# Thirteen instead of twelve buffers for streamed weight rows in a gated attention and feed-forward layer on eight cores

## The chip, the cores and the metric

The kernel runs on all eight cores of one Trainium2 chip. Each core computes one of the eight batch elements; the cores exchange nothing. The metric is the device time in microseconds of the slowest core. An engine's instructions run in the order in which they are written: TensorE (PE) multiplies, ScalarE (ACT) and VectorE (DVE) work on what it leaves in PSUM, SyncE (SP) and GpSimd (POOL) start the transfers. Engines wait for one another through semaphores, all set by hand in this kernel.

## The reference, cut to what matters

```python
xn = layernorm(x)                                # x: 4096 x 1024 per core
s  = attention(xn)                               # causal, done before the stage of this case
h = silu(xn @ w1.T * w1_s) * (xn @ w2.T * w2_s)  # 4096 x 4096
h = gelu(h @ h1.T * h1_s)                        # 4096 x 4096, h1: 4096 x 4096
h = gelu(h @ h2.T * h2_s)                        # 4096 x 4096, h2: 4096 x 4096
g = silu(h @ w3.T * w3_s)                        # 4096 x 1024
out = x + s * g
```

The weights of the feed-forward part are -1, 0 or 1 in float32, with a float32 scale per output column.

## The kernel before, in words

Preparation, layer norm and attention take the first part of the program. The change is in the last one, the feed-forward part (from L762), which goes over eight tiles of 512 rows (`tk` from 0 to 7). Activations lie transposed in SBUF as `hA` and `hB`, 32 chunks of 128 hidden columns by 512 rows each. A tile has these stages:

- The first layer (`st1_consume`, PE at L947 and L956, products at L979 into `hA`). Its weights go through buffers of their own, `wb1` and `wb2`.
- The two square layers, `stage` 0 (`hA` to `hB`) and `stage` 1 (`hB` to `hA`), PE at L1133. Each goes over four groups `g` of 1024 output columns. A group holds all eight PSUM banks `ps8` (one for 128 output columns) and sums over 32 weight chunks. A chunk is 128 rows by 1024 columns, 256 KB in bf16.
- The last layer, PE at L1244, one group of 32 chunks of `w3`.

So there are nine groups in a row per tile, of 256 matmuls of 512 columns each. A group is written in nine blocks `b`, of four steps `t` each (the ninth has three). In step `t` banks `2k` and `2k+1` use chunk `t - k`, k from 0 to 3: the banks run staggered, two by two. Blocks 0 to 7 begin with a wait for all four of their chunks, `4b` to `4b+3`. Block 0 also waits for the activation functions of the group before to have emptied all eight banks. Block 8 needs no new chunk and has only the 12 matmuls of the banks that run behind.

The chunks lie in 12 buffers `wsm` (2 KB per partition each); chunk `c` goes into buffer `c % 12`. Each new group counts from chunk 0 again. In tiles 1 to 7 SP loads the chunks (L1104 and L1218) from bf16 copies in DRAM. Before each load it waits, at L69, for `wsm_free` of the buffer, the count that PE reaches at the end of the block in which the buffer's former chunk was used for the last time:

```python
for t in range(tlo, thi + 1):
    c = t - 3
    if 0 <= c <= 31:
        wsm_free[c % 12] = (P4, P4.n)
```

So chunk 24 is free at the end of block 6, chunks 25 to 28 at the end of block 7, and chunks 29 to 31 at the end of block 8, with the group's last matmul.

In tile 0 the copies don't exist yet. SP loads the float32 rows (L1060 for the square layers, 512 KB) into five buffers `swf3`, and each load waits for the scaling of the row four before. DVE scales them into `wsm` (L1079, L1195), after waiting for `wsm_free` and for the store of the buffer's former content. POOL stores the result to DRAM (L1091, L1207) for the later tiles. PE waits there for DVE.

In tiles 0 to 6 POOL loads, after the first layer, the next tile's `xnf3` and the next tile's first two groups of `wb` weights (L1006, L1020, L1024), while PE starts on the first square layer.

Of the kernel before, what the change touches and what calls it, by code (L numbers as in the profile page):

```python
# [13 lines left out]
ALU = mybir.AluOpType  # L14
AX = mybir.AxisListType

S = 4096
D = 1024
DQK = 128
# [52 lines left out]
def build_program(debug=False, ntiles=8):  # L72
# [43 lines left out]
    with es:  # L116
# [29 lines left out]
        Lws4 = [SM(f"Lws{i}") for i in range(12)]  # L146
        Lww = SM("Lww")
        Lxn = SM("Lxn")
        Lsxp = [SM("Lsxa"), SM("Lsxb")]
# [6 lines left out]
        Owsp = [SM(f"Ows{i}") for i in range(12)]  # L156

        block = es.enter_context(nc.Block())

# [602 lines left out]
        with esB, nc.named_scope("ph3_ffn"):  # L762
# [5 lines left out]
            wb2 = [esB.enter_context(nc.sbuf_tensor(f"wb2_{i}", [128, 4096], BF16))  # L768
                   for i in range(2)]
            wsm = [esB.enter_context(nc.sbuf_tensor(f"wsm{i}", [128, 1024], BF16))  # L770
                   for i in range(12)]
# [34 lines left out]
            for tk in range(ntiles):  # L806
# [225 lines left out]
                for stage, (wsrc, wsrcf, scv, hin, hout) in enumerate(  # L1032
                        [(h1b, h1t_d, h1s_d, hA, hB),
                         (h2b, h2t_d, h2s_d, hB, hA)]):
                    for g in range(4):
# [10 lines left out]
                        for b in range(9):  # L1046
                            tlo, thi = 4 * b, min(4 * b + 3, 34)
                            if b <= 7:
                                if tk == 0:
                                    base = len(st0_cast)  # L1050
                                    lf_cnt = []

                                    @block.sync
                                    def _(sync, wsrcf=wsrcf, g=g, b=b, base=base,
                                          lf=lf_cnt):
                                        for j, ic in enumerate(range(4 * b, 4 * b + 4)):
                                            idx = base + j
                                            if idx >= 4:
                                                _w(sync, V4, st0_cast[idx - 4])
                                            Lfp[idx % 5].dinc(sync.dma_start(  # L1060
                                                swf3[idx % 5][:, :],
                                                wsrcf[ic * 128:(ic + 1) * 128,
                                                      g * 1024:(g + 1) * 1024]))
                                            lf.append(Lfp[idx % 5].n)

                                    @block.vector
                                    def _(vector, g=g, b=b, base=base, lf=lf_cnt,
                                          lb_here=lb_here):
                                        _w(vector, Lb, lb_here)
                                        for j, ic in enumerate(range(4 * b, 4 * b + 4)):  # L1070
                                            idx = base + j
                                            _w(vector, Lfp[idx % 5], lf[j])
                                            h, n = wsm_free[ic % 12]
                                            if h is not None:
                                                _w(vector, h, n)
                                            if Owsp[ic % 12].n:
                                                _w(vector, Owsp[ic % 12],
                                                   Owsp[ic % 12].n)
                                            ins = vector.tensor_tensor(  # L1079
                                                wsm[ic % 12][:, :],  # L1080
                                                swf3[idx % 5][:, :],
                                                sbc1p[g % 2][:, :], ALU.mult)
                                            V4.inc(ins)
                                            st0_cast.append(V4.n)
                                    sbc_war2[g % 2] = (V4, V4.n)

                                    @block.gpsimd
                                    def _(gpsimd, wsrc=wsrc, g=g, b=b, base=base):
                                        for j, ic in enumerate(range(4 * b, 4 * b + 4)):
                                            _w(gpsimd, V4, st0_cast[base + j])  # L1090
                                            Owsp[ic % 12].dinc(gpsimd.dma_start(  # L1091
                                                wsrc[ic * 128:(ic + 1) * 128,
                                                     g * 1024:(g + 1) * 1024],
                                                wsm[ic % 12][:, :]))
                                    lw3_blk = [(V4, st0_cast[base + j])
                                               for j in range(4)]
                                else:
                                    @block.sync
                                    def _(sync, wsrc=wsrc, g=g, b=b):
                                        for ic in range(4 * b, 4 * b + 4):  # L1100
                                            h, n = wsm_free[ic % 12]
                                            if h is not None:
                                                _w(sync, h, n)
                                            Lws4[ic % 12].dinc(sync.dma_start(  # L1104
                                                wsm[ic % 12][:, :],
                                                wsrc[ic * 128:(ic + 1) * 128,
                                                     g * 1024:(g + 1) * 1024]))
                                    lw3_blk = [(Lws4[(4 * b + j) % 12],
                                                Lws4[(4 * b + j) % 12].n)
                                               for j in range(4)]  # L1110

                            @block.tensor
                            def _(tensor, stage=stage, g=g, b=b, hin=hin,
# [14 lines left out]
                                for t in range(tlo, thi + 1):  # L1128
                                    for o8 in range(8):
                                        c = t - (o8 // 2)  # L1130
                                        if c < 0 or c > 31:
                                            continue
                                        ins = tensor.matmul(  # L1133
                                            ps8[o8][:, :],
                                            wsm[c % 12][:, o8 * 128:(o8 + 1) * 128],
                                            hin[:, c * 512:(c + 1) * 512],
                                            start=(c == 0), stop=(c == 31))
                                        if c == 31:
# [26 lines left out]
                for b4 in range(9):  # L1165
                    tlo, thi = 4 * b4, min(4 * b4 + 3, 34)
                    if b4 <= 7:
                        if tk == 0:
# [15 lines left out]
                            def _(vector, b4=b4, base=base, lf=lf_cnt,  # L1184
                                  lb_here=lb_here):
                                _w(vector, Lb, lb_here)
                                for j, ic in enumerate(range(4 * b4, 4 * b4 + 4)):
                                    idx = base + j
                                    _w(vector, Lfp[idx % 5], lf[j])
                                    h, n = wsm_free[ic % 12]  # L1190
                                    if h is not None:
                                        _w(vector, h, n)
                                    if Owsp[ic % 12].n:
                                        _w(vector, Owsp[ic % 12], Owsp[ic % 12].n)
                                    ins = vector.tensor_tensor(  # L1195
                                        wsm[ic % 12][:, :],
                                        swf3[idx % 5][:, :], sbc1p[0][:, :],
                                        ALU.mult)
                                    V4.inc(ins)
# [4 lines left out]
                            def _(gpsimd, b4=b4, base=base):  # L1204
                                for j, ic in enumerate(range(4 * b4, 4 * b4 + 4)):
                                    _w(gpsimd, V4, st0_cast[base + j])
                                    Owsp[ic % 12].dinc(gpsimd.dma_start(  # L1207
                                        w3b[ic * 128:(ic + 1) * 128, :],
                                        wsm[ic % 12][:, :]))
                            lw4_blk = [(V4, st0_cast[base + j]) for j in range(4)]  # L1210
                        else:
                            @block.sync
                            def _(sync, tk=tk, b4=b4):
                                for ic in range(4 * b4, 4 * b4 + 4):
                                    h, n = wsm_free[ic % 12]
                                    if h is not None:
                                        _w(sync, h, n)
                                    Lws4[ic % 12].dinc(sync.dma_start(  # L1218
                                        wsm[ic % 12][:, :],
                                        w3b[ic * 128:(ic + 1) * 128, :]))  # L1220
                            lw4_blk = [(Lws4[(4 * b4 + j) % 12],
                                        Lws4[(4 * b4 + j) % 12].n) for j in range(4)]

                    @block.tensor
                    def _(tensor, tk=tk, b4=b4, tlo=tlo, thi=thi,
# [11 lines left out]
                        for t in range(tlo, thi + 1):  # L1237
                            for q in range(4):
                                for od in range(2):
                                    bank = q * 2 + od  # L1240
                                    ic = t - (bank // 2)
                                    if ic < 0 or ic > 31:
# [5 lines left out]
                                        wsm[ic % 12][:, od * 512:(od + 1) * 512],  # L1248
# [6 lines left out]
                    for t in range(tlo, thi + 1):  # L1255
                        c = t - 3
                        if 0 <= c <= 31:
                            wsm_free[c % 12] = (P4, P4.n)

                s4q = s4b1 + 96  # L1260
                gts_free0 = gts_free
# [157 lines left out]
```

How the kernel before makes its waits and increments, by code:

```python
def _w(eng, sem, val):  # L67
    if val > 0:
        eng.wait_ge(sem.h, val)
# [94 lines left out]
                @engf  # L164
                def _(eng, snap=snap):
                    for h, n in snap:
                        eng.wait_ge(h, n)
# [95 lines left out]
                @block.vector  # L263
                def _(vector):
                    vector.wait_ge(V0.h, V0.n)
                    ins = vector.memset(bvec_sb[0:1, 0:512], MASKVAL)
                    V0.inc(ins)
# [2 lines left out]
                @block.gpsimd  # L270
                def _(gpsimd):
                    _w(gpsimd, V0, v0_bvec)
                    Gp.dinc(gpsimd.dma_start(
                        bass.AP(bvd, 0, [[BLEN, 1], [1, BLEN]]),
                        bvec_sb[0:1, :]))
                    gpsimd.wait_ge(Gp.h, 16)
                    Gp.dinc(gpsimd.dma_start(
                        bass.AP(toepd, 0, [[128 * 512, 5], [512, 128], [1, 512]]),
                        bass.AP(bvd, 128, [[128, 5], [-1, 128], [1, 512]])))
                    gpsimd.wait_ge(Gp.h, 32)
                    for t in range(5):
                        Gp.dinc(gpsimd.dma_start(
                            toep5[:, t * 512:(t + 1) * 512], toepd[t, :, :]))
                    Gp.dinc(gpsimd.dma_start(
                        b31v[:, :], bass.AP(bvd, BLEN - 1, [[0, 128], [1, 1]])))
# [529 lines left out]
                        @engf  # L815
                        def _(eng, snap0=snap0):
                            for hh, nn in snap0:
                                eng.wait_ge(hh, nn)
```

## Time and profile before

| What | us |
|---|---|
| median of two timed runs, slowest core | 6887.86 (6880.34 to 6895.38) |
| the profiled execution's own time | 6881.5 |
| span of its slowest core (core 7) | 6880.0 |
| spans of all cores | 6837.2 to 6880.0 |
| PE busy on core 7 | 5613.4 (82%) |
| DVE, ACT, POOL busy | 1057.4, 742.3, 423.9 |

The profile is of one execution, on its slowest core. The span goes from the first to the last instruction, and 1.5 us of the execution's own time lie around it. Busy shares are means over parts of the program with different limits: the attention part, tile 0, in which weights come in float32 and go out again, and the seven tiles after it. So each part has to be looked at for itself. The granted clock is given as a share of full speed (2.4 GHz): 1.00 is the upper level and 0.50 the lower one (1.2 GHz).

### The profile page before, as it was taken

What the parts mean: (1) busy time and instruction counts of PE and PEld (TensorE: products, weight loads), DVE (VectorE), ACT (ScalarE), POOL (GpSimd) and SP (SyncE); (2) the same over time, 40 slices, a digit from 0 to 9 for tenths busy, and PEclk for the clock granted to TensorE, in tenths of its full rate; (3) what the DMA queues carried; (4) which work ended last, traced back from release to release, by engine and by line L of the source; (5) the groups of instructions that cost most, each with busy time, mean ns of one, the idle gap of its engine ahead of it and who ended that gap; (6) DMA issues with size and microseconds to landing.
All of it is one profiled execution on the core that took longest, in us unless ns stands there. A gap on an engine that the chain in (4) does not pass through costs nothing.

```text
span 6880.0 us, 66669 instructions; the slowest of 8 cores (6837.2 to 6880.0 us)
## 1 busy us (share of the span) xinstructions
PE 5613.4 (82%) x24662; PEld 2448.9 (36%) x24662; DVE 1057.4 (15%) x1241; ACT 742.3 (11%) x1082; POOL 423.9 (6%) x796
## 2 busy tenths in 40 slices
PE   0666565677778998999889988998999889989997
PEld 0222222223233443344334433443344334433443
DVE  4444324444430000000000001000100010001000
ACT  4222200000001000100110011001100110011000
POOL 0000013211111000100010001000100010000000
PEclk9877788888889999999999999999999999999998
DMA  4220048999975444544454445444544454444443
GB/s 138 98 80 31 20 133 245 303 284 290 289 255 155 140 131 150 159 141 130 145 161 134 140 147 159 131 142 144 165 131 144 148 159 130 143 148 131 130 144 122
DMA packets 525689, 1061.68 MB, mean 154 GB/s; under 512 B 65696, under 2 KB 152736, under 8 KB 523328
## 3 DMA queue, kind: packets, MB, share of 16 engines
q1 hardware_dynamic: 463200, 849.21, 41.8%
q0 software_dynamic: 62176, 208.20, 8.7%
q8 instruction: 208, 3.41, 0.2%
q14 instruction: 105, 0.86, 0.0%
HBM read 922.93 MB, written 135.53 MB: 154 GB/s over the span
## 4 chain that ended last, share of the span: by engine, by line
PE 66%; DMA 21%; DVE 5%; issue 4%; ACT 2%; SPq 1%; POOL 0%; DVEq 0%; ACTq 0%; POOLq 0%
PE ps L1133 44%; PE ps L1244 5%; PE ps L947 5%; PE ps L956 5%; DMA swf<-h2t 4%; DMA swf<-h1t 4%; PE pav L720 4%; DMA wsm<-h1b 3%; DMA wsm<-h2b 2%; DMA swf<-w1t 2%; DMA x_t<-x 2%; DMA xa<-x 2%; PE pv L548 1%; DVE wsm L1079 1%; DMA swf<-w3t 1%
## 5 line engine op out<-in xcount | busy, mean ns | idle before, releaser
L1133 PE MATMUL ps<-hA,wsm 128*128 128x512 bf16 x8192 | 1863.8, 391 | 235.2 <-DVE wsm L1079 101.0
L1133 PE MATMUL ps<-hB,wsm 128*128 128x512 bf16 x8192 | 1858.7, 391 | 209.3 <-DVE wsm L1079 87.6
L1133 PEld LDWEIGHTS ps<-hA,wsm 128*128 128x128 bf16 x8192 | 815.8, 100 | 1283.3 <-issue 383.6
L1133 PEld LDWEIGHTS ps<-hB,wsm 128*128 128x128 bf16 x8192 | 816.5, 100 | 1251.5 <-issue 346.9
L947 PE MATMUL ps<-xnf,wb 128*128 128x512 bf16 x2048 | 793.3, 387 | 304.5 <-DVE hA L979 250.4
L956 PE MATMUL ps<-xnf,wb 128*128 128x512 bf16 x2048 | 792.5, 387 | 0.0
L1289 DVE TENSOR_TENSOR cmb<-gts,s_t 128x1024 f32<-128x1024 f32 x32 | 39.2, 1225 | 3997.9 <-ACT gts L1349 3850.8
L1244 PE MATMUL ps<-wsm,hA 128*128 128x512 bf16 x2048 | 458.8, 388 | 40.0 <-DVE wsm L1195 14.7
L947 PEld LDWEIGHTS ps<-xnf,wb 128*128 128x128 bf16 x2048 | 203.6, 99 | 579.8 <-issue 354.1
L1079 DVE TENSOR_TENSOR wsm<-swf,sbc 128x1024 bf16<-128x1024 f32 x256 | 311.4, 1224 | 406.3 <-DMA swf<-h1t 187.5
L1333 ACT ACTIVATE hA<-ps 128x512 bf16<-128x512 f32 x256 | 135.6, 599 | 1932.4 <-PE ps L1133 1932.4
L1244 PEld LDWEIGHTS ps<-wsm,hA 128*128 128x128 bf16 x2048 | 203.0, 100 | 295.8 <-issue 66.1
L1333 ACT ACTIVATE hB<-ps 128x512 bf16<-128x512 f32 x256 | 133.8, 606 | 1462.4 <-PE ps L1133 1462.3
L956 PEld LDWEIGHTS ps<-xnf,wb 128*128 128x128 bf16 x2048 | 203.3, 99 | 244.6 <-issue 18.3
L979 DVE TENSOR_TENSOR hA<-tsil,ps 128x512 bf16<-128x512 f32 x256 | 172.2, 686 | 655.5 <-ACT tsil L1318 655.5
L1303 POOL DMA_DIRECT2D out<-s_t x32 | 17.2, 539 | 4054.9 <-DVE s_t L1294 4054.9
L720 PE MATMUL pav<-Vt,attst 128*128 128x512 bf16 x1152 | 260.4, 390 | 0.0
L1318 ACT ACTIVATE tsil<-ps 128x512 f32<-128x512 f32 x256 | 152.9, 597 | 952.5 <-PE ps L947 942.7
L482 PE MATMUL ptp<-sid,xn_tm 128*128 128x128 bf16 x256 | 28.4, 279 | 241.3 <-DVE xn_tm L469 241.3
L651 PE MATMUL psc<-Q,K 128*128 128x512 bf16 x144 | 76.5, 540 | 173.1 <-DVE t1w L675 129.3
L720 PEld LDWEIGHTS pav<-Vt,attst 128*128 128x128 bf16 x1152 | 115.3, 100 | 143.8 <-issue 14.7
L548 PE MATMUL pv<-wvb,xnf 128*128 128x512 bf16 x512 | 115.9, 386 | 2.4 <-DVE vtmp L563 2.4
(70 smaller groups left out, 1401.4 us busy)
## 6 DMA issues: line engine op xcount, KB each, us to landing
wsm<-h1b SPq DMA_DIRECT2D x896, 256.0 KB, 4.7
wsm<-h2b SPq DMA_DIRECT2D x896, 256.0 KB, 4.5
swf<-h1t SPq DMA_DIRECT2D x128, 512.0 KB, 9.6
swf<-h2t SPq DMA_DIRECT2D x128, 512.0 KB, 9.1
wsm<-w3b SPq DMA_DIRECT2D x224, 256.0 KB, 3.8
wb<-w1b SPq DMA_DIRECT2D x336, 128.0 KB, 3.6
wb<-w2b SPq DMA_DIRECT2D x336, 128.0 KB, 3.7
xa<-x SPq DMA_DIRECT2D x64, 512.0 KB, 3.4
```

The source lines that it names most:

```text
L548: ins = tensor.matmul(pv[gi % 2][:, :], xnf[t8 % 2][:, ic * 512 + sub * 128: ic * 512 + (sub + 1) * 128], wvb[:, ic * 1024 + oc2 * 512: ic ...
L651: ins = tensor.matmul(psc[par][:, :], K[:, Jc * 128:(Jc + 1) * 128], Q[:, I * 512:(I + 1) * 512], start=True, stop=True)
L720: ins = tensor.matmul(pav[bank][:, :], attst[I % 2][:, Jc * 512 + q * 128: Jc * 512 + (q + 1) * 128], Vt[:, Jc * 1024 + dv * 512: Jc * 102 ...
L947: ins = tensor.matmul(ps8[o4][:, :], wb1[g % 2][:, ic * 512 + o4 * 128: ic * 512 + (o4 + 1) * 128], xnf3[:, ic * 512:(ic + 1) * 512], star ...
L956: ins = tensor.matmul(ps8[4 + o4][:, :], wb2[g % 2][:, ic * 512 + o4 * 128: ic * 512 + (o4 + 1) * 128], xnf3[:, ic * 512:(ic + 1) * 512], ...
L979: ins = vector.tensor_tensor(hA[:, oc * 512:(oc + 1) * 512], tsil[o4][:, :], ps8[4 + o4][:, :], ALU.mult)
L1079: ins = vector.tensor_tensor(wsm[ic % 12][:, :], swf3[idx % 5][:, :], sbc1p[g % 2][:, :], ALU.mult)
L1133: ins = tensor.matmul(ps8[o8][:, :], wsm[c % 12][:, o8 * 128:(o8 + 1) * 128], hin[:, c * 512:(c + 1) * 512], start=(c == 0), stop=(c == 31))
L1244: ins = tensor.matmul(ps8[bank][:, :], hA[:, ic * 512 + q * 128: ic * 512 + (q + 1) * 128], wsm[ic % 12][:, od * 512:(od + 1) * 512], star ...
L1289: ins = vector.tensor_tensor(cmb[:, :], gts4[:, q * 1024:(q + 1) * 1024], s_t[q % 2][:, :], ALU.mult)
L1318: ins = scalar.activation(tsil[o4][:, :], ps8[o4][:, :], AF.Silu)
L1333: ins = scalar.activation(hout[:, oc * 512:(oc + 1) * 512], ps8[o8][:, :], AF.Gelu)
```

## The change

The number of `wsm` buffers, with their semaphores for loads and stores, becomes a name, `NWSM`, and its value is 13 instead of 12. Every index `% 12` becomes `% NWSM`. Nothing is added to or taken from any engine's list of instructions; a chunk's buffer, and with it what the load or the scaling waits for, is what changes. The new line near the top makes each later line number one higher. The core of the diff:

```diff
+NWSM = 13
...
-            wsm_free = [(None, 0)] * 12
+            wsm_free = [(None, 0)] * NWSM
...
                                         for ic in range(4 * b, 4 * b + 4):
-                                            h, n = wsm_free[ic % 12]
+                                            h, n = wsm_free[ic % NWSM]
                                             if h is not None:
                                                 _w(sync, h, n)
-                                            Lws4[ic % 12].dinc(sync.dma_start(
-                                                wsm[ic % 12][:, :],
+                                            Lws4[ic % NWSM].dinc(sync.dma_start(
+                                                wsm[ic % NWSM][:, :],
...
                             for t in range(tlo, thi + 1):
                                 c = t - 3
                                 if 0 <= c <= 31:
-                                    wsm_free[c % 12] = (P4, P4.n)
+                                    wsm_free[c % NWSM] = (P4, P4.n)
```

The first place is SP's list at the end of a group of the second square layer in tile 7: the loads of chunks 28 to 31, then those of chunks 0 to 4 of the next group. Before:

```order
L1104 DMA wsm4<-h2b 128x1024 [waits P4]
L1104 DMA wsm5<-h2b 128x1024 [waits P4]
L1104 DMA wsm6<-h2b 128x1024 [waits P4]
L1104 DMA wsm7<-h2b 128x1024 [waits P4]
L1098 UNCONDITIONAL_BRANCH
L1104 DMA wsm0<-h2b 128x1024 [waits P4]
L1104 DMA wsm1<-h2b 128x1024 [waits P4]
L1104 DMA wsm2<-h2b 128x1024 [waits P4]
L1104 DMA wsm3<-h2b 128x1024 [waits P4]
```

And the same stretch with the change:

```order
L1105 DMA wsm2<-h2b 128x1024 [waits P4]
L1105 DMA wsm3<-h2b 128x1024 [waits P4]
L1105 DMA wsm4<-h2b 128x1024 [waits P4]
L1105 DMA wsm5<-h2b 128x1024 [waits P4]
L1099 UNCONDITIONAL_BRANCH
L1105 DMA wsm0<-h2b 128x1024 [waits P4]
L1105 DMA wsm1<-h2b 128x1024 [waits P4]
L1105 DMA wsm2<-h2b 128x1024 [waits P4]
L1105 DMA wsm3<-h2b 128x1024 [waits P4]
```

Chunks 28 to 31 lie in buffers 4 to 7 before and in buffers 2 to 5 now, so buffer 3, into which chunk 3 of the next group goes, holds chunk 27 before and chunk 29 now.

The second place is DVE's list at the same point of tile 0, with the scalings of chunks 28 to 31 and of chunks 0 to 3 (`Lfp` is the float32 load, `Ows` the store of the buffer). Before:

```order
L1079 TENSOR_TENSOR wsm4<-swf3_0,sbc1_0 128x1024 [waits Lb,Lfp0,P4,Ows4]
L1079 TENSOR_TENSOR wsm5<-swf3_1,sbc1_0 128x1024 [waits Lfp1,P4,Ows5]
L1079 TENSOR_TENSOR wsm6<-swf3_2,sbc1_0 128x1024 [waits Lfp2,P4,Ows6]
L1079 TENSOR_TENSOR wsm7<-swf3_3,sbc1_0 128x1024 [waits Lfp3,P4,Ows7]
L1066 UNCONDITIONAL_BRANCH
L1079 TENSOR_TENSOR wsm0<-swf3_4,sbc1_1 128x1024 [waits Lb,Lfp4,P4,Ows0]
L1079 TENSOR_TENSOR wsm1<-swf3_0,sbc1_1 128x1024 [waits Lfp0,P4,Ows1]
L1079 TENSOR_TENSOR wsm2<-swf3_1,sbc1_1 128x1024 [waits Lfp1,P4,Ows2]
L1079 TENSOR_TENSOR wsm3<-swf3_2,sbc1_1 128x1024 [waits Lfp2,P4,Ows3]
```

And with the change:

```order
L1080 TENSOR_TENSOR wsm2<-swf3_0,sbc1_0 128x1024 [waits Lb,Lfp0,P4,Ows2]
L1080 TENSOR_TENSOR wsm3<-swf3_1,sbc1_0 128x1024 [waits Lfp1,P4,Ows3]
L1080 TENSOR_TENSOR wsm4<-swf3_2,sbc1_0 128x1024 [waits Lfp2,P4,Ows4]
L1080 TENSOR_TENSOR wsm5<-swf3_3,sbc1_0 128x1024 [waits Lfp3,P4,Ows5]
L1067 UNCONDITIONAL_BRANCH
L1080 TENSOR_TENSOR wsm0<-swf3_4,sbc1_1 128x1024 [waits Lb,Lfp4,P4,Ows0]
L1080 TENSOR_TENSOR wsm1<-swf3_0,sbc1_1 128x1024 [waits Lfp0,P4,Ows1]
L1080 TENSOR_TENSOR wsm2<-swf3_1,sbc1_1 128x1024 [waits Lfp1,P4,Ows2]
L1080 TENSOR_TENSOR wsm3<-swf3_2,sbc1_1 128x1024 [waits Lfp2,P4,Ows3]
```

The next group's chunk 0 goes into the buffer of chunk 24 before and into that of chunk 26 now, and chunk 3 into that of chunk 29; order and count of the scalings are the same.

## Rows read from the trace of the kernel before

**Rows 1.** Stretches: us, busy of each engine, granted clock, DMA share, GB/s.

```profile
1182.00:2010.00 828.00, 605.36 (x2388) 247.67 (x2389) 360.53 (x301) 42.67 (x78) 174.64 (x325) 0.87 0.95 287
...
2645.60:6880.00 4234.40, 3819.88 (x17142) 1692.40 (x17140) 198.50 (x248) 369.26 (x651) 129.39 (x245) 0.96 0.47 143
```

**Rows 2.** The page's chain that ended last, by line.

```profile
PE ps L1133 44%; PE ps L1244 5%; PE ps L947 5%; PE ps L956 5%; DMA swf<-h2t 4%; DMA swf<-h1t 4%; PE pav L720 4%; DMA wsm<-h1b 3%; DMA wsm<-h2b 2%; DMA swf<-w1t 2%; DMA x_t<-x 2%; DMA xa<-x 2%; PE pv L548 1%; DVE wsm L1079 1%; DMA swf<-w3t 1%
```

**Rows 3.** Waits of PE from 2500 us on: total us, times, longest.

```profile
PE ps L1133 <- issue: 83.6, 21, 5.4
PE ps L1133 <- DMA wsm<-h2b: 64.5, 17, 5.1
PE ps L1133 <- DMA wsm<-h1b: 50.8, 19, 4.9
PE ps L1244 <- DMA wsm<-w3b: 14.7, 4, 4.2
```

**Rows 4.** Timeline at a group's end in tile 2: start, us, instruction, idle before.

```profile
3207.98 0.32 SPq L1104 DMA_DIRECT2D wsm<-h2b  x1
...
3210.57 0.32 SPq L1104 DMA_DIRECT2D wsm<-h2b  x1
...
3214.44 1.95 PE L1133 MATMUL ps<-hB,wsm 128*128 128x512 bf16 x6 [3.95 <-issue]
```

**Rows 5.** Chain of waits at three group ends in tile 2: start, us, what.

```profile
3208.86 4.57 DMA wsm<-h2b
3213.43 1.01 issue
...
3269.91 5.21 DMA wsm<-h2b
...
3331.60 4.22 DMA wsm<-w3b
```

**Rows 6.** All loads of L1104 (first row), then four single ones, each with its landing.

```profile
DMA to landing us min/median/max: 2.9/4.6/10.2
...
L1104 SPq DMA_DIRECT2D wsm<-h2b x1: 381/381/381, 3209.3 to 3209.3; - x1
...
DMA to landing us min/median/max: 5.2/5.2/5.2
...
L1104 SPq DMA_DIRECT2D wsm<-h2b x1: 319/319/319, 3210.6 to 3210.6; - x1
...
DMA to landing us min/median/max: 4.6/4.6/4.6
...
L1104 SPq DMA_DIRECT2D wsm<-h2b x1: 320/320/320, 3271.6 to 3271.6; - x1
...
DMA to landing us min/median/max: 4.9/4.9/4.9
...
L1218 SPq DMA_DIRECT2D wsm<-w3b x1: 320/320/320, 3333.3 to 3333.3; - x1
...
DMA to landing us min/median/max: 4.7/4.7/4.7
```

**Rows 7.** The 6 us after three waits of PE at group ends, columns as rows 1.

```profile
3214.40:3220.40 6.00, 5.96 (x20) 2.42 (x21) 0.00 (x0) 0.00 (x0) 0.00 (x0) 0.72 0.64 213
2643.20:2649.20 6.00, 5.96 (x28) 2.75 (x29) 0.00 (x0) 0.00 (x0) 0.00 (x0) 1.00 0.81 279
3786.10:3792.10 6.00, 5.99 (x15) 2.09 (x16) 0.00 (x0) 0.00 (x0) 0.00 (x0) 0.50 0.51 195
```

**Rows 8.** Timeline at a group's end in tile 0, columns as rows 4.

```profile
1478.19 1.23 DVE L1079 TENSOR_TENSOR wsm<-swf,sbc 128x1024 bf16<-128x1024 f32 x1 [4.69 <-DMA swf<-h1t]
...
1482.96 4.63 DVE L1079 TENSOR_TENSOR wsm<-swf,sbc 128x1024 bf16<-128x1024 f32 x4 [3.54 <-PE ps L1133]
...
1487.46 4.87 PE L1133 MATMUL ps<-hA,wsm 128*128 128x512 bf16 x14 [2.08 <-DVE wsm L1079]
```

**Rows 9.** Stretch of tile 0 around that restart, columns as rows 1.

```profile
1484.00:1487.00 3.00, 1.38 (x7) 0.41 (x5) 3.00 (x4) 2.25 (x5) 1.08 (x3) 1.00 0.54 87
```

**Rows 10.** Tile 2, first square group: PE's wait, and landing of the three loads before.

```profile
PE ps L1133 <- DMA wsm<-h1b: 3.4, 1, 3.4
...
DMA to landing us min/median/max: 6.5/7.9/9.2
```

More of the change, by code:

```diff
@@ L145, in build_program @@
         Lwbp = [SM("Lwbp0"), SM("Lwbp1")]
-        Lws4 = [SM(f"Lws{i}") for i in range(12)]
+        Lws4 = [SM(f"Lws{i}") for i in range(NWSM)]
         Lww = SM("Lww")
@@ L155, in build_program @@
         Owfp = [SM("Owf0"), SM("Owf1")]
-        Owsp = [SM(f"Ows{i}") for i in range(12)]
+        Owsp = [SM(f"Ows{i}") for i in range(NWSM)]
         block = es.enter_context(nc.Block())
@@ L770, in build_program @@
             wsm = [esB.enter_context(nc.sbuf_tensor(f"wsm{i}", [128, 1024], BF16))
-                   for i in range(12)]
+                   for i in range(NWSM)]
             tsil = [esB.enter_context(nc.sbuf_tensor(f"tsil{i}", [128, 512], F32))
@@ L1072, in _ @@
                                             _w(vector, Lfp[idx % 5], lf[j])
-                                            h, n = wsm_free[ic % 12]
+                                            h, n = wsm_free[ic % NWSM]
                                             if h is not None:
                                                 _w(vector, h, n)
-                                            if Owsp[ic % 12].n:
-                                                _w(vector, Owsp[ic % 12],
-                                                   Owsp[ic % 12].n)
+                                            if Owsp[ic % NWSM].n:
+                                                _w(vector, Owsp[ic % NWSM],
+                                                   Owsp[ic % NWSM].n)
                                             ins = vector.tensor_tensor(
-                                                wsm[ic % 12][:, :],
+                                                wsm[ic % NWSM][:, :],
                                                 swf3[idx % 5][:, :],
@@ L1090, in _ @@
                                             _w(gpsimd, V4, st0_cast[base + j])
-                                            Owsp[ic % 12].dinc(gpsimd.dma_start(
+                                            Owsp[ic % NWSM].dinc(gpsimd.dma_start(
                                                 wsrc[ic * 128:(ic + 1) * 128,
                                                      g * 1024:(g + 1) * 1024],
-                                                wsm[ic % 12][:, :]))
+                                                wsm[ic % NWSM][:, :]))
                                     lw3_blk = [(V4, st0_cast[base + j])
@@ L1100, in _ @@
                                         for ic in range(4 * b, 4 * b + 4):
-                                            h, n = wsm_free[ic % 12]
+                                            h, n = wsm_free[ic % NWSM]
                                             if h is not None:
                                                 _w(sync, h, n)
-                                            Lws4[ic % 12].dinc(sync.dma_start(
-                                                wsm[ic % 12][:, :],
+                                            Lws4[ic % NWSM].dinc(sync.dma_start(
+                                                wsm[ic % NWSM][:, :],
                                                 wsrc[ic * 128:(ic + 1) * 128,
                                                      g * 1024:(g + 1) * 1024]))
-                                    lw3_blk = [(Lws4[(4 * b + j) % 12],
-                                                Lws4[(4 * b + j) % 12].n)
+                                    lw3_blk = [(Lws4[(4 * b + j) % NWSM],
+                                                Lws4[(4 * b + j) % NWSM].n)
                                                for j in range(4)]
@@ L1134, in _ @@
                                             ps8[o8][:, :],
-                                            wsm[c % 12][:, o8 * 128:(o8 + 1) * 128],
+                                            wsm[c % NWSM][:, o8 * 128:(o8 + 1) * 128],
                                             hin[:, c * 512:(c + 1) * 512],
@@ L1189, in _ @@
                                     _w(vector, Lfp[idx % 5], lf[j])
-                                    h, n = wsm_free[ic % 12]
+                                    h, n = wsm_free[ic % NWSM]
                                     if h is not None:
                                         _w(vector, h, n)
-                                    if Owsp[ic % 12].n:
-                                        _w(vector, Owsp[ic % 12], Owsp[ic % 12].n)
+                                    if Owsp[ic % NWSM].n:
+                                        _w(vector, Owsp[ic % NWSM], Owsp[ic % NWSM].n)
                                     ins = vector.tensor_tensor(
-                                        wsm[ic % 12][:, :],
+                                        wsm[ic % NWSM][:, :],
                                         swf3[idx % 5][:, :], sbc1p[0][:, :],
@@ L1206, in _ @@
                                     _w(gpsimd, V4, st0_cast[base + j])
-                                    Owsp[ic % 12].dinc(gpsimd.dma_start(
+                                    Owsp[ic % NWSM].dinc(gpsimd.dma_start(
                                         w3b[ic * 128:(ic + 1) * 128, :],
-                                        wsm[ic % 12][:, :]))
+                                        wsm[ic % NWSM][:, :]))
                             lw4_blk = [(V4, st0_cast[base + j]) for j in range(4)]
@@ L1214, in _ @@
                                 for ic in range(4 * b4, 4 * b4 + 4):
-                                    h, n = wsm_free[ic % 12]
+                                    h, n = wsm_free[ic % NWSM]
                                     if h is not None:
                                         _w(sync, h, n)
-                                    Lws4[ic % 12].dinc(sync.dma_start(
-                                        wsm[ic % 12][:, :],
+                                    Lws4[ic % NWSM].dinc(sync.dma_start(
+                                        wsm[ic % NWSM][:, :],
                                         w3b[ic * 128:(ic + 1) * 128, :]))
-                            lw4_blk = [(Lws4[(4 * b4 + j) % 12],
-                                        Lws4[(4 * b4 + j) % 12].n) for j in range(4)]
+                            lw4_blk = [(Lws4[(4 * b4 + j) % NWSM],
+                                        Lws4[(4 * b4 + j) % NWSM].n) for j in range(4)]
                     @block.tensor
@@ L1247, in _ @@
                                            ic * 512 + (q + 1) * 128],
-                                        wsm[ic % 12][:, od * 512:(od + 1) * 512],
+                                        wsm[ic % NWSM][:, od * 512:(od + 1) * 512],
                                         start=(ic == 0), stop=(ic == 31))
@@ L1257, in build_program @@
                         if 0 <= c <= 31:
-                            wsm_free[c % 12] = (P4, P4.n)
+                            wsm_free[c % NWSM] = (P4, P4.n)
                 s4q = s4b1 + 96
```

## The prediction, made before the changed kernel ran

> **What bounds the kernel now.** I cut the span into stretches first, since the buffers are used in the feed-forward part alone. Tile 0's square and last layers and its surroundings (828.0 us) have their DMA engines busy 95% of the time at 287 GB/s: float32 weights come in, bf16 copies go out, and data sets the pace. Tiles 1 to 7 (4234.4 us) have DMA at 47% and PE busy for 3819.9 us, at a mean granted clock of 0.96: PE sets the pace [rows 1]. The chain of waits, read next, agrees: L1133 and L1244 are 49% of the span, and loads of `wsm` another 5% [rows 2]. So what can change is what PE waits for. The waits of PE from 2500 us on show it: behind L1133 and L1244 there are 61 waits of 213.6 us for a load of a chunk or for "issue" [rows 3]. Seven tiles with eight passages from one of the nine groups to the next make 56 places, and a look at the timeline puts nearly all of these waits there: 3 to 5 us each, once per group, and almost none inside a group. A group end is therefore the place to understand.
>
> At such an end SP starts a load at 3207.98, as PE ends block 7, and another at 3210.57, as it ends block 8 and with it the group: the 12 matmuls of block 8 lie between, 2.6 us. PE starts again at 3214.44 after 3.95 us [rows 4]. The chain names the last cause: the load started at 3208.86 lands at 3213.43, and PE starts 1.01 us later, after its row of waits for the banks [rows 5]. By the code this is chunk 3 of the new group. Chunks 1, 2 and 3 go where chunks 25, 26 and 27 were, all free at the end of block 7, and start 0.4 us apart. Chunk 4 (3209.3) is free then too; chunks 5 and on wait for block 8.
>
> **The change part by part.** With 13 buffers, chunk `c` of a new group finds another predecessor, since 32 is not a multiple of 13. Chunks 0, 1 and 2 go where 26, 27 and 28 were, free at the end of block 7. Chunk 3 goes where 29 was, free only at the end of block 8, and block 0 can't start without it. Everything behind chunk 3 in SP's queue is held as well: chunk 4 now, and 5 to 12, which were held to that point by chunk 5 before. In no group does PE get to block 1 before they land, as block 0's own 20 matmuls take over 4 us.
>
> *Chunk 3 in tiles 1 to 7.* Its start moves from 3208.86 to 3210.57, which is where chunk 5 starts today. When does it land? Lowest: with the shortest landing of any such load, 2.9 us [rows 6], at 3213.5, hardly later than the 3213.4 of today, so 0. Highest: with the 5.2 us of chunk 4's load, the slowest beside it [rows 6], at 3215.8, so 2.3 us. Nearest row: the load that today starts at 3210.57 and lands after 4.6 us, at 3215.2, with four loads ahead of it. Chunk 3 will have three. Chunk 4 lands today at 3214.5 and chunk 5 at 3215.2, so one place in the queue is worth 0.7 us. That gives 3214.5, which is 1.1 us later than today. At the two other ends the same working gives 3271.6 + 4.9 - 0.7 = 3275.8 against 3269.91 + 5.21 = 3275.1 (0.7 us), and 3333.3 + 4.7 - 0.7 = 3337.3 against 3331.60 + 4.22 = 3335.8 (1.5 us) [rows 5, 6]. I take their mean, 1.1 us. Times 56: **+62 us** (0 to 129).
>
> *The clock after the wait.* After such a wait the granted clock is mostly at its lower level (1.2 GHz) for a while: in 6 us PE does 20 matmuls at a mean of 0.72, where 28 fit at 1.00, and 15 after the wait of 5.1 us that ends at 3786.1 [rows 7]. At 0.216 us each the two losses are 1.7 and 2.8 us; the 3.2 us wait before 2643.2 cost nothing. Longer waits lose more, not strictly. If one place in four goes up by one of these steps (1.7 or 1.1 us), it is 0.3 us on average. Times 56: **+17 us** (from 0, all as today, to 1.1 us at each place, 62).
>
> *Tile 0, eight group ends.* Chunk 0's scaling starts at 1478.19 today, in chunk 24's freed buffer; from 1482.96, with block 7's end, the next ones follow, and PE starts at 1487.46 [rows 8]. Now chunk 0 waits for block 7's end too, and four scalings of 1.2 us stand in a row where three did: PE starts 1.2 us later. The float32 load that waits for chunk 0's scaling also starts up to 4.8 us later (1482.96 - 1478.19), with the DMA engines down to 0.54 around the restart [rows 9], in a stage where data sets the pace. A place costs between 0 (the queue catches up) and 4.8 us. I take 2.5 us, one 512 KB load and its store at the stage's 287 GB/s being 2.7 us, at five of the eight ends, as in the others chunk 0's row lands no earlier than block 7 ends: **+12 us** (0 to 38).
>
> *First square group of tiles 1 to 6.* POOL's loads for the next tile crowd the engines there and PE waits before block 3 for chunk 15, the last of three loads that land after 6.5, 7.9 and 9.2 us [rows 10]. With 13 buffers chunk 12 is loaded ahead and chunk 15 has one load less in front, 1.3 to 1.4 us by the differences of these three. Six times 1.4: **-8 us** (0 to -20, the whole wait of 3.4 us six times). Inside all other groups the extra buffer lets one load in four start a block earlier, and hides nothing, since PE doesn't wait there [rows 3].
>
> The sum is 62 + 17 + 12 - 8 = +83 us. On the profiled execution's 6881.5 us that is 6964.5. This execution lies 6 us under the median of the timed runs (6887.9), on which it would be 6971; I say 6967.
>
> **The rivals.** *The late load flies alone* (no slower). By the time it starts, the three before it are nearly through, so it lands with the 2.9 us minimum, when chunk 2 does or just after. Then the two large terms are 0 and the time is 6881.5 + 12 - 8 = 6886. For it speaks that minimum; against it that at all three ends the load which starts at that very instant took 4.6 to 4.9 us [rows 6]. The Trainium skill, "DMA: Bandwidth & Descriptors", in "Anatomy of one DMA — SWDGE (gpsimd) path", gives a fixed 2.0 us plus the bytes at 436 GB/s for one transfer; that is for transfers issued by GpSimd, and for 256 KB it would make 2.6 us, an estimate that is below every load in rows 6, so here the trace does not agree.
>
> *The whole queue shares the engines* (slower by over 2%). From 3210.57 on SP issues chunks 3 to 12, ten loads without a pause. If the later ones take engine time from chunk 3, it lands after 5.2 us, and the longer waits leave the clock at 1.2 GHz as after 3786.1: (2.3 + 1.1) x 56 + 4 = 194 us, so 7076. It decides from (138 - 4) / 56 = 2.4 us per group end on. Against it: today chunks 5 to 11 follow one another just so, and the first of them isn't later than 4.9 us.
>
> *The extra buffer hides the loads* (faster by over 2%). If PE's waits came from too little read-ahead and the 13th buffer took them away, up to 213.6 us would go [rows 3], to 6668. Against it stands the arithmetic of the buffers: at a group's end less is ahead than before, three chunks instead of five.
>
> **How the numbers follow.** Forecast, +0.5 to +2%: 0.62. Alone: 0.22. Shared queue: 0.12. Hidden loads: 0.02; 0.02 are left for what I don't see. About 2% is also what a measurement of this kernel can tell from no change, so the likeliest result counts as the same. The range goes from 6900, where chunk 3 comes 0.3 us later and the clock costs nothing, to 7050, where it comes 2 us later and the clock takes 0.9. Below it lies most of the second case, above it most of the third; within 2%: 0.84, slower by more 0.14, faster by more 0.02.
>
> **What would show it.** In the changed kernel's timeline the load of chunk 3 should start 0.1 us after a group's last matmul, and only three loads should stand between the end of block 7 and it. PE's waits at group ends should be near 5 us, with their sum at 56 places up from 213.6 us by some 60; PE's busy time, which holds the slow matmuls, up by some 20; tile 0 longer by 10 to 15; the wait in the first square group shorter. Waits at 4 us or less would make the second case right, waits over 6 us the third. If PE waited inside groups, or if the sum of waits fell, the reading of the buffers would be wrong altogether.

## The result, and the profile after

| | before | with 13 buffers |
|---|---|---|
| profiled execution, us | 6881.5 | 6995.6 |
| span of the slowest core, us | 6880.0 | 6994.1 |
| PE busy on it, us | 5613.4 | 5644.0 |
| ratio of the timed runs | 1 | 1.0191 (1.0170 to 1.0212) |

The changed kernel is 1.9% slower, with an interval of 1.7 to 2.1%. Some executions of every kernel here (six of eleven of the kernel before, four of seven of the last variant below, run beside it) show a lower granted clock on the cores of one or both dies; the ratios and times below leave those out, and the table's figures for late12 are from its four undisturbed cores.

The same stretches as in [rows 1], of the changed kernel's slowest core (core 3; busy of PE, PEld, DVE, ACT, POOL, then granted clock, DMA share, GB/s):

```profile
1182.00:2010.00 828.00, 588.36 (x2307) 239.98 (x2308) 351.27 (x295) 37.35 (x69) 171.68 (x319) 0.86 0.95 284
2645.60:6994.00 4348.40, 3862.58 (x17243) 1708.11 (x17240) 198.53 (x248) 373.46 (x659) 129.37 (x245) 0.95 0.46 140
```

The stretch with tile 0 looks as it did. The second one grows by 114 us, PE's busy time in it by 43 us (3862.6 against 3819.9), but it isn't the same work in both kernels: the changed one comes later to 2645.6 and has 101 more matmuls behind it, some 22 us at 0.216 us each (an estimate). Over equal work, from tile 1's first matmul to the end, PE is busy for 4412.7 us against 4386.5, a mean over the six cores of each kernel whose traces hold every matmul: 26 us more, of the 103 us by which this part grows (table below). The rest is idle time. PE's waits from 2500 us on, as in [rows 3]:

```profile
PE ps L1134 <- issue: 115.3, 22, 6.7
PE ps L1134 <- DMA wsm<-h2b: 76.4, 16, 7.1
PE ps L1134 <- DMA wsm<-h1b: 67.6, 17, 7.1
PE ps L1245 <- DMA wsm<-w3b: 23.2, 5, 5.1
PE ps L1245 <- issue: 10.2, 2, 5.2
```

The last of these lines has its like in the kernel before, and it isn't in [rows 3]:

```profile
PE ps L1244 <- issue: 10.6, 3, 4.3
```

With it the waits are about as many as before (62 against 64), and each is longer: 292.7 us in all against 224.2. The waits haven't moved into the groups, they have grown at the group ends. One such end, in tile 2, from the timeline (start, us, instruction, idle before and what ended it), as [rows 4]:

```profile
3239.81 0.32 SPq L1105 DMA_DIRECT2D wsm<-h2b  x1
...
3241.94 0.38 PE L1134 MATMUL ps<-hB,wsm 128*128 128x512 bf16 x1
...
3242.40 0.32 SPq L1105 DMA_DIRECT2D wsm<-h2b  x1
...
3247.84 2.72 PE L1134 MATMUL ps<-hB,wsm 128*128 128x512 bf16 x6 [5.52 <-DMA wsm<-h2b]
```

The first row is chunk 0's load, at the end of block 7. The third is chunk 3's: it starts 0.08 us after the last matmul of the group (3241.94 + 0.38), where SP waited for it. The chain of waits gives its landing, and that of the next ends, as [rows 5]:

```profile
3242.40 4.46 DMA wsm<-h2b
3246.86 0.98 issue
...
3306.07 3.48 DMA wsm<-h2b
...
3368.14 3.01 DMA wsm<-w3b
```

Landing takes 3.0 to 4.5 us at these three ends of core 3, and the waits there are 5.5, 4.5 and 4.1 us. The third end leads into the last layer. Over all cores chunk 3 of `w3` lands in 3.6 us and chunk 3 of the square layers in 4.5; why was not tried. What follows is slower too. The 6 us after each of the three restarts, columns as in [rows 7]:

```profile
3247.80:3253.80 6.00, 5.96 (x15) 2.14 (x16) 0.00 (x0) 0.00 (x0) 0.00 (x0) 0.53 0.76 286
3310.50:3316.50 6.00, 5.97 (x18) 2.29 (x19) 0.00 (x0) 0.00 (x0) 0.00 (x0) 0.64 0.90 315
3372.10:3378.10 6.00, 5.96 (x20) 2.42 (x21) 0.00 (x0) 0.00 (x0) 0.00 (x0) 0.72 0.89 316
```

After the longest wait PE does 15 matmuls, after the shortest 20, where 28 fit at full clock.

Single ends scatter, so I took the mean over all of them: 56 on each of eight cores, from the start and landing times of the loads and the start of each matmul in the trace. "Clock loss" is what the first 59 matmuls after a restart take over 0.216 us each. Two of the eight cores lack some 2% of their matmuls in each trace, which adds some 0.07 us to every figure of clock loss (without them 1.52 before and 2.07 with the change); differences between rows keep their size. The last column but one goes from tile 1's first matmul to the end, the last one over tile 0's square and last layers; both are means over the cores.

| kernel | start of chunk 3's load from group end | its landing | PE's wait | clock loss | tiles 1 to 7 | tile 0 |
|---|---|---|---|---|---|---|
| before | -1.63 | 2.87 | 3.87 | 1.57 | 4860 | 800 |
| changed | 0.08 | 4.46 | 5.46 | 2.13 | 4963 | 808 |
| late12 | 0.09 | 3.96 | 4.96 | 2.03 | 4943 | 810 |
| moved13 | -1.15 | 3.93 | 4.93 | 2.31 | 5251 | 814 |
| hold13 | 0.08 | 3.73 | 4.73 | 2.06 | 4923 | 814 |
| tiles17_13 | 0.08 | 4.39 | 5.39 | 2.08 | 4957 | 800 |
| tile0_13 | -1.63 | 2.85 | 3.85 | 1.64 | 4853 | 811 |
| rot12 | -8.5 | -4.2 | 1.23 | 0.07 | 4619 | 807 |
| rot13 | -9.0 | -4.9 | 1.23 | 0.08 | 4606 | 797 |
| rot12_banks_2 | -8.5 | -4.2 | none | 0.11 | 4545 | 799 |
| rot13_banks | -9.0 | -5.0 | none | 0.08 | 4521 | 797 |

(The two figures of 1.23 are of single ends; the mean of PE's waits for ACT is 1.26 in both kernels. All are in us. Kernels that are alike in tiles 1 to 7, as before and tile0_13, or changed and tiles17_13, differ there by 6 to 7 us.)

### The profile page after: what moved, and what is told of

It reads as the page before. It is cut to its first block, busy times and chain, and to the rows that moved or that the text cites. A ratio compares the mean times of both kernels' runs of the same rounds, so it can differ in the third digit from the quotient of the medians.

```text
span 6994.1 us, 66669 instructions; the slowest of 8 cores (6936.2 to 6994.1 us)
## 1 busy us (share of the span) xinstructions
PE 5644.0 (81%) x24662; PEld 2457.8 (35%) x24662; DVE 1056.2 (15%) x1241; ACT 742.1 (11%) x1082; POOL 423.9 (6%) x796
## 4 chain that ended last, share of the span: by engine, by line
PE 68%; DMA 20%; DVE 5%; issue 4%; ACT 2%; SPq 0%; POOL 0%; DVEq 0%; ACTq 0%; POOLq 0%
PE ps L1134 46%; PE ps L1245 5%; PE ps L948 5%; PE ps L957 5%; DMA swf<-h1t 4%; DMA swf<-h2t 4%; PE pav L721 4%; DMA wsm<-h2b 2%; DMA wsm<-h1b 2%; DMA swf<-w1t 2%; DMA x_t<-x 2%; PE pv L549 2%; DMA xa<-x 1%; DVE wsm L1080 1%; DMA swf<-w2t 1%
```

## The experiments

Ratios without an interval are of the times given to the kernel before's. For late12, moved13, hold13 and rot12 that is 6897 us (6895.8 and 6898.3 us, run beside them); for rot13, tile0_13 and tiles17_13, beside which it has no time that can be compared, it is 6883 us, the middle of all its times. The two differ by 0.2%, and so may these ratios.

**late12: twelve buffers, chunk 3 held to the group's end.**

```diff
                                             h, n = wsm_free[ic % NWSM]
                                             if h is not None:
                                                 _w(sync, h, n)
+                                            if ic == 3 and (stage, g) != (0, 0):
+                                                _w(sync, P4, P4.n)
```

(and the same for the last layer; `NWSM` is 12 in this kernel)

> Twelve buffers as before, but in tiles 1 to 7 the load of chunk 3 waits for the end of the group before it (tile 0 as before). Theory 1 (the late start of chunk 3 is the cause): it starts 0.1 us after the group's last matmul, PE's waits at group ends grow from 3.9 to about 5.4 us and the clock loss from 1.6 to 2.1 us each, so 56 x 2.1 = 118 us and a ratio to before of 1.016 to 1.019. Theory 2 (the thirteenth buffer itself costs, by its place in SBUF or by other orders inside the groups): the ratio is 1.00 to 1.005.

Measured: 6992.8 and 7058.1 us, ratios of 1.014 and 1.023, too far apart to place it beside the change by time alone; both are slower than before. The trace places it: tiles 1 to 7 take 83 of the 103 us that the change adds to them. The wait at a group end is 4.96 us, 1.1 us more than before and less than the forecast 5.4, with a clock loss 0.5 us larger. So the late start alone, with no thirteenth buffer, does most of the harm, and the rival of a buffer that costs in itself falls. Chunk 0 is loaded a block earlier here, as before: chunk 3 has two loads in front of it, not three, and eight behind it, not nine, and it lands after 3.87 us, not 4.38. These two differences together are worth 0.5 us. By the price of the loads behind that hold13 shows below, the one behind is a small part of it (an estimate).

**moved13: thirteen buffers, the last three chunks moved.**

```diff
+BUF = [c % NWSM for c in range(29)] + [6, 7, 8]
...
-                                            h, n = wsm_free[ic % NWSM]
+                                            h, n = wsm_free[BUF[ic]]
```

(and at each other place that takes a chunk's buffer)

> Thirteen buffers, but chunks 29, 30 and 31 of each group go into buffers 6, 7 and 8, so that chunks 0 to 5 of the next group find buffers that are free at the end of block 7. Theory 1: chunk 3 starts 1.15 us before the group's end, as the fourth load in a row, and lands 3.7 us after it as chunk 4 did before; PE's wait is 4.7 us, 0.85 us more than before, the clock loss some 0.3 us more: 65 us in all, ratio 1.007 to 1.011. Theory 2: 1.017 to 1.021 as with the change.

Measured: 7291.9 and 7306.7 us, 1.058, far off both. My edit had a flaw of its own, which the chain of waits at one group end shows (start, us, what):

```profile
3246.89 2.87 DMA wsm<-h2b
3249.76 0.14 issue
3249.90 7.51 PE ps L1135 x34
...
3258.40 5.81 DMA wsm<-h2b
3264.21 0.98 issue
```

Chunk 31 now takes the buffer of chunk 21, free only at the end of block 6, and block 7 needs it at once: a second wait of some 3 us in nearly every group, in front of the one at the end. The total doesn't tell the theories apart. The group end, read alone, comes out near theory 1: chunk 3 starts at -1.15, and PE waits for 4.93 us (forecast 4.7) and not for the 5.46 of the change, with a larger clock loss than forecast. There a start 1.23 us earlier brings the landing forward by only 0.53 us, as the load then takes 5.08 us. The run also shows the rule at block 7: a chunk whose buffer is freed by the block just before it costs a whole landing, 2.87 us here.

**hold13: the changed kernel, chunk 4 held until chunk 3 has landed.**

```diff
                                             h, n = wsm_free[ic % NWSM]
                                             if h is not None:
                                                 _w(sync, h, n)
+                                            if ic == 4:
+                                                _w(sync, Lws4[3], Lws4[3].n)
```

> The changed kernel, but in tiles 1 to 7 SP waits for the landing of chunk 3 before it starts chunk 4. Theory 3 (the nine loads started behind chunk 3 take engine time from it): chunk 3 lands 3.0 to 3.4 us after its start instead of 4.4, PE's waits fall from 5.5 to 4.3 us, 56 x 1.1 = 60 us less, ratio to before 1.008 to 1.012. Theory 4 (it is slowed by the three loads ahead and by its own latency): landing after 4.4 us, ratio 1.017 to 1.021; no new wait at block 1 in either case, since chunks 4 to 7 land some 9.5 us after the group's end and block 1 begins after 11.

Measured: 6968.4 us, ratio 1.010, in theory 3's range. Chunk 3 lands 3.65 us after its start (3.73 - 0.08) instead of 4.38, which is neither theory's landing (3.0 to 3.4, or 4.4), and tiles 1 to 7 take 40 us less than with the change. Two landings of it in the chain:

```profile
3252.15 3.66 DMA wsm<-h2b
3255.81 1.01 issue
...
3314.04 3.82 DMA wsm<-h2b
3317.86 1.01 issue
```

Both theories hold a part. The loads started behind chunk 3 cost it 0.7 us. It is still some 0.7 us over the shortest landing in [rows 6], 2.9 us; that the three loads ahead are the cause of this rest was not shown by itself. One wait added to SP takes back 40 of the 103 us.

**rot12: twelve buffers, the index runs on.**

```diff
+            gb = -32
...
                         blk_done = {}
+                        gb += 32
...
-                                            h, n = wsm_free[ic % NWSM]
+                                            h, n = wsm_free[(gb + ic) % NWSM]
```

(and at each other place that takes a chunk's buffer)

> Twelve buffers, but the buffer index runs on over the groups instead of starting anew at 0, so that chunks 0 to 3 of a group take the buffers of chunks 20 to 23 of the one before. Theory 1: these loads start in blocks 5 and 6 and land before the group ends; PE's wait falls from 3.9 to about 1.5 us (the activation functions of the last banks), and after so short a wait the clock stays up: 56 x (2.4 + 1.5) = 218 us less, 6665 us, ratio 0.965 to 0.972. Rival: the loads' rate and not their start bounds PE, so that the waits only move into the groups: ratio 0.995 to 1.00.

Measured: 6646.8 and 6653.7 us, 0.964: 3.6% faster than before, a little more than forecast. The rival falls. The timeline at a group end, and the 6 us after it:

```profile
3213.77 11.17 PE L1136 MATMUL ps<-hB,wsm 128*128 128x512 bf16 x51
...
3223.96 2.07 ACT L1337 ACTIVATE hA<-ps 128x512 bf16<-128x512 f32 x4 [0.21 <-PE ps L1136]
3226.17 4.04 PE L1136 MATMUL ps<-hB,wsm 128*128 128x512 bf16 x18 [1.23 <-ACT hA L1337]
```

```profile
3226.20:3232.20 6.00, 6.00 (x28) 2.69 (x29) 0.00 (x0) 0.00 (x0) 0.00 (x0) 1.00 0.64 220
```

What ends PE's wait is now ACT, after 1.23 us, and 28 matmuls follow in 6 us at a clock of 1.00. So the clock loss goes with the long waits: of the 241 us saved in tiles 1 to 7, 56 x 2.64 = 148 us are waits and 56 x 1.5 = 84 us the clock.

**rot13: the same with thirteen.** The edit is that of rot12 with `NWSM = 13`.

> Thirteen buffers with the index running on over the groups. Theory 1 (only the restart of the index made the thirteenth buffer harmful): no wait at group ends beyond the 1.3 us for the banks, and the waits inside the first square group of tiles 1 to 6 (24 us with twelve buffers) fall by some 7 us: 6640 us, ratio to before 0.963 to 0.970, the same as or just under twelve running buffers. Rival (a thirteenth buffer costs in itself): 0.3% or more over twelve running buffers, so above 0.970.

Measured: 6622.0 and 6624.8 us, 0.962 of 6883 us. Tiles 1 to 7 take 4606 us, 13 us less than with twelve running buffers, about twice what like kernels differ by. The waits before block 3 of the first square groups fall from 16.1 to 10.4 us (sum over tiles 1 to 6, mean over the cores), near the 7 us forecast. So the buffer costs nothing once its index doesn't start anew, and seems to help a little.

**tile0_13 and tiles17_13: the change in one part of the program.**

```diff
             for tk in range(ntiles):
+                nw = 13 if tk == 0 else 12
```

(tiles17_13 has `12 if tk == 0 else 13`; each `% NWSM` becomes `% nw`)

> Thirteen buffers in tile 0 alone, twelve in tiles 1 to 7. By the prediction tile 0's square and last layers get 12 us longer (by the traces of before and after 8 us, as the mean over cores), the rest stays: ratio 1.000 to 1.003. Rival (tile 0 carries a large part of the 1.9%): ratio above 1.006.

> Twelve buffers in tile 0, thirteen in tiles 1 to 7. Theory 1: 56 group ends with a wait 1.6 us longer and a clock loss 0.6 us larger, less some 7 us in the first square groups: 100 to 120 us, ratio 1.014 to 1.019, PE's wait at a group end 5.5 us. Rival (tile 0 carries a large part): below 1.010.

Measured: tile0_13 6869.1 and 6879.4 us, 0.999; tiles17_13 6984.0 and 6993.2 us, 1.015, with a wait of 5.39 us. The loss is in tiles 1 to 7, and the rival that puts a large part of it into tile 0 falls. Tile 0's own layers take 811 us in tile0_13 and 800 in tiles17_13, which is the 12 us forecast; but late12, whose tile 0 is that of before, also shows 810 us on its four cores. A tile 0 that moves by 10 us between executions of like code doesn't settle a term of that size.

**rot12_banks, rot13_banks: PE waits for one bank at a time.**

```diff
                                 if b == 0:
-                                    for o8 in range(8):
-                                        h, n = bank_free[o8]
-                                        if h is not None:
-                                            _w(tensor, h, n)
...
+                                        if c == 0:
+                                            h, n = bank_free[o8]
+                                            if h is not None:
+                                                _w(tensor, h, n)
                                         ins = tensor.matmul(
```

> Twelve buffers with the index running on, and PE waits for each bank's activation just before that bank's first matmul instead of for all eight at the start of block 0. If the 64 us of waits on ACT at group ends, 1.3 us each, are the banks 6 and 7 alone, they go: banks 0 and 1 are free when the group ends, and 12 matmuls (2.6 us) come before bank 6 is needed. 6650 - 70 = 6580 us, ratio 0.953 to 0.959. Rival: PE finds no work there either (chunk or bank late by another 1 us): ratio 0.963 or more.

> The same kernel as rot12_banks once more, on another chip, since its profile was taken at a granted clock of 0.82 on all eight cores. Same theories: 6580 us (0.953 to 0.959) where the clock stays up; 6640 us and more where the chip lowers it.

> Thirteen buffers with the running index, and PE waits for each bank just before its first matmul. If the chip grants this kernel the same clock as the others, the 64 us of waits on ACT at group ends go: 6622 - 64 = 6560 us, ratio to before 0.950 to 0.957. Rival (with almost no waits left in the square layers PE draws so much that the chip lowers the clock of all cores, to 0.82 as in the first look at the kernel with twelve buffers): most runs above 6640 us, PE free of waits but each matmul longer.

rot12_banks, the first time, has no time that can be compared: in its profile all eight cores are at a granted clock of 0.82 to 0.83. The same kernel on another chip (rot12_banks_2) took 6580.9 us in its profile, ratio 0.955 (0.951 to 0.959), as forecast. rot13_banks: 6529.7 us in its profile, ratio 0.9505 (0.947 to 0.954), also as forecast, and the fastest kernel of this study. PE's waits from 2500 us on, of its slowest core:

```profile
PE ps L949 <- DVE hA L981: 141.6, 42, 15.1
PE ps L1135 <- DVE hA L981: 9.9, 6, 1.6
PE ps L949 <- ACT gts L1352: 9.0, 6, 1.5
PE ps L1135 <- DMA wsm<-h1b: 7.0, 6, 2.6
```

Of the 64 waits and 224.2 us in the square and last layers that were for weights or "issue", 7.0 us are left, beside 9.9 us for the first layer's results (11.9 before); what remains is in the first layer (L949). The clock rival falls for this execution: over 100 us without any wait the granted clock is 1.00, on all eight cores (the slowest is shown). Its executions over the 6640 us that the rival names are of the kind left out above, no more frequent than with the kernel before, so a tie to the missing waits is not shown.

```profile
3800.00:3900.00 100.00, 100.00 (x465) 45.36 (x464) 0.00 (x0) 8.47 (x16) 0.00 (x0) 1.00 0.52 152
```

## Why the prediction was right, and which terms were mis-sized

**The mechanism** held at each step. The late buffer of chunk 3 moves its load behind the group's last matmul; about as many waits, at the same places, get longer; no new wait appears inside groups. late12 shows it without the buffer, rot13 shows the buffer without it. The forecast of 1.2% slower lay on the right side, and the measured 1.9% within the range, at the upper edge of the +0.5 to +2% that was thought likeliest.

**Two readings** behind it were loose, without a part in the sum, which multiplies one group end by 56. The stretch called tiles 1 to 7, from 2645.6 on, holds tile 1's last layer and tiles 2 to 7, with 48 of the 56 group ends; tiles 1 to 7 take 4860 us. And the 61 waits from 2500 us on belong to 51 group ends and to other places, above all one inside the first square group of a tile.

**Chunk 3 in tiles 1 to 7**, forecast 1.1 us at each end, 62 us: measured 1.59 us (4.46 - 2.87), which is 89 us. This is the step that was too small. I took today's fifth load and gave it 0.7 us back for one load less in front. That 0.7 us was the distance between two landings whose loads had started 1.3 us apart, so it was no price of a place. At the mean the fifth load landed 4.71 us after its start, so the working gives 4.0 us; chunk 3 took 4.38. A place in front is worth at most about 0.5 us (late12), and there are more loads behind chunk 3 than behind the fifth (nine instead of six), where hold13 showed all nine to cost 0.7 us together: 4.71 - 0.5 + 0.2 = 4.4 us, an estimate. At the mean the landing moved by 1.6 us for a start 1.7 us later.

**The clock**, forecast 0.3 us at each end, 17 us: measured 0.56 us (2.13 - 1.57), 31 us. It was too small, in part for the same reason: the waits grew by half as much again as I thought. The other part is the share of one place in four, which was a guess: the loss grew by 0.35 us for each us of wait, not by 0.27. The direction was right: longer waits, more matmuls at the lower level.

**First square group of tiles 1 to 6**, forecast -8 us: the waits before block 3 sum to 22.9 us before and 12.0 after, mean over the cores, -11 us. The sign was right and the size near.

**Tile 0**, forecast +12 us: 807.7 against 800.2 us, +7.5 us, unsettled within the 10 us scatter. What I read from its order happened, though. At a group end of tile 0 four scalings now stand in a row behind block 7, and PE starts after 3.24 us where it was 2.08 [rows 8], 1.16 us more; the DMA engines fall to 0.24 of their time and 11 GB/s in between, lower than in [rows 9].

```profile
1589.60 4.63 DVE L1080 TENSOR_TENSOR wsm<-swf,sbc 128x1024 bf16<-128x1024 f32 x4 [9.26 <-PE ps L1134]
...
1595.26 1.01 PE L1134 MATMUL ps<-hB,wsm 128*128 128x512 bf16 x2 [3.24 <-issue]
```

```profile
1590.00:1593.00 3.00, 2.02 (x10) 0.69 (x8) 3.00 (x3) 2.79 (x6) 1.04 (x2) 1.00 0.24 11
```

The four sum to 89 + 31 - 11 + 8 = 117 us; the mean span of the eight cores grew by 111 us, from 6854.9 to 6965.9. The 6 us between them stay open.

**The rivals.** *The late load flies alone* is wrong: even with SP held behind it, it took 3.65 us at the mean and not 2.9. By the Trainium skill ("DMA: Bandwidth & Descriptors", "Anatomy of one DMA — SWDGE (gpsimd) path") a transfer of this size would take 2.6 us, an estimate from its fit for GpSimd. No load of the square layers' weights landed that soon (shortest 2.8 us), but a few of `w3` did (2.4 us). *The whole queue shares the engines* has the right mechanism and too high a price: the landing took 4.38 us and not 5.2, with 0.7 us of it from the loads behind. The total came to its threshold of 2% all the same: 1.9%, with an interval that reaches over it. *The extra buffer hides the loads* is wrong as the kernel stands. Once the index runs on, the buffer brings 13 us.

## What to carry to other kernels

A ring of buffers whose index restarts with each group doesn't get deeper with each buffer: the first chunks of the next group get the buffers of chunk `32 - 32 % n` and on, and where those are among the last few, the ring is empty at each restart. Here the remainder of 32 by 13 puts chunk 3 behind chunk 29; an index that runs on adds no instruction to any engine's list and gave 3.6%, against 1.9% lost by one more buffer. Ask of each load that opens a group which instruction frees its buffer, and whether a whole landing lies between that one and the first use.

## What was not expected of the hardware

- A wait of PE costs more than its length. The mean loss to the clock after it was 1.57 us behind waits of 3.87 us and 2.13 us behind waits of 5.46 us, some 40% on top of the wait. Behind waits of 1.23 us it was 0.07 us, which is what the missing matmul records alone make up.
- The time from start to landing of a 256 KB load depends on its neighbours in the queue: at the mean 3.65 us with three ahead and none behind, 3.87 us with two ahead and eight behind, 4.38 us with three ahead and nine behind. The first and the last differ in the loads behind alone.
- All eight cores ran the 100 us shown of a square layer without a wait at a granted clock of 1.00 in rot13_banks; in the profile of the like kernel rot12_banks they were at 0.82. The Trainium skill ("TensorE: Matmul & The Clock Gate", Part 1) says that a die goes to 13/16 of the clock, 0.81, when three of its cores run dense matmuls. The second observation agrees with that level; the first doesn't agree that it must come. What decides between them was not tried.
